# Embedding and attention stages in one program, with VectorE's order and the sends of the slots moved

**Trace summary.** The page is one execution under the profiler, slowest core; times in us unless marked ns, Lnnn a source line. Parts: engine busy times, 40 slices in busy tenths (PEclk is TensorE's granted clock), DMA queues, the critical chain, the costliest instruction groups (busy, mean ns, idle before and its releaser), DMA issues. The chain is left out here.

```text
span 1547.6 us, 36119 instructions
## 1 busy us (share of the span) xinstructions
PE 1169.6 (76%) x11349; PEld 931.6 (60%) x11350; DVE 909.5 (59%) x2612; ACT 863.9 (56%) x1738; POOL 898.2 (58%) x1188
## 2 busy tenths in 40 slices
PE   1788888888478988888888899820789888988700
PEld 0566766666356767666667677620678777777600
DVE  2677777777346888878788788631122222222277
ACT  1565666666267878777778787510343434434355
POOL 5656666663413578887878887676235344343523
PEclk9999999999799999999999999955799999999955
DMA  5766667664100111111111111100353554435299
GB/s 163 222 212 200 223 208 224 207 208 138 69 1 29 43 57 50 50 54 69 42 39 38 37 35 39 37 33 18 97 171 114 177 168 163 149 102 181 77 321 330
DMA packets 112474, 185.56 MB, mean 120 GB/s; under 512 B 17287, under 2 KB 80310, under 8 KB 110256
## 3 DMA queue, kind: packets, MB, share of 16 engines
q1 hardware_dynamic: 87952, 134.75, 26.4%
q0 software_dynamic: 24352, 48.72, 10.1%
HBM read 92.00 MB, written 87.88 MB: 116 GB/s over the span
## 5 line engine op out<-in xcount | busy, mean ns | idle before, releaser
L604 POOL DMA_INDIRECT slots<-b_rows,b_sidx x256 | 259.3, 1013 | 75.6 <-issue 73.2
L1295 POOL DMA_INDIRECT back<-c_yl,c_dl x101 | 98.2, 972 | 159.1 <-DVE c_yl L1257 134.4
L1223 ACT ACTIVATE c_ht<-c_ph,c_b 128x128 f32<-128x128 f32 x256 | 73.2, 369 | 168.7 <-PE c_ph L1179 168.7
L909 DVE TENSOR_REDUCE b_mxp<-b_s 128x16 f32<-128x2048 f32 x64 | 146.8, 2293 | 34.9 <-PE b_s L638 34.9
L222 POOL DMA_INDIRECT a_emb<-in_table,a_ids x128 | 133.4, 1042 | 40.8 <-issue 36.3
L795 ACT ACTIVATE b_et<-b_s 128x2048 f32<-128x2048 f32 x64 | 119.3, 1864 | 5.2 <-PE b_s L653 5.2
L1215 ACT ACTIVATE c_htl<-c_ph,c_b 128x384 f32<-128x384 f32 (+2 forms) x132 | 75.9, 588 | 55.6 <-PE c_ph L1153 52.5
L653 PE MATMUL b_s<-b_qa,b_kp 32*128 32x128 f32 x2048 | 76.8, 287 | 38.7 <-DVE b_mxp L909 38.5
L1153 PE MATMUL c_ph<-c_xtl,w 128*128 128x384 f32 (+2 forms) x264 | 92.5, 501 | 16.0 <-DVE c_xtl L1248 15.2
L1295 POOL DMA_INDIRECT back<-c_y,c_d x64 | 62.1, 971 | 63.5 <-DVE c_y L1271 49.6
L653 PEld LDWEIGHTS b_s<-b_qa,b_kp 32*128 32x128 f32 x2048 | 64.5, 190 | 56.5 <-DVE b_mxp L909 55.3
(11 more groups left out here) (171 smaller groups left out, 3205.0 us busy)
## 6 DMA issues: line engine op xcount, KB each, us to landing
w<-in_w SPq DMA_DIRECT2D x64, 576.0 KB
slots<-a_zrow SPq DMA_DIRECT2D x64, 528.0 KB, 4.2
back<-b_zeros SPq DMA_DIRECT2D x16, 1024.0 KB, 3.9
d_got<-back SPq DMA_DIRECT2D x32, 512.0 KB, 5.8
out<-d_res POOLq DMA_DIRECT2D x32, 256.0 KB, 5.5
a_prev<-a_emb SPq DMA_DIRECT2D x32, 224.0 KB
a_next<-a_emb SPq DMA_DIRECT2D x32, 224.0 KB
c_x<-slots SPq DMA_DIRECT2D x64, 66.0 KB, 3.6
```

Of the source, the lines that this page charges most:

```text
L604: nc_g.indirect_dma_start(ins["slots"], bass.IndirectOffsetOnAxis(ap=sidx[d8 % 2][:, 2 * t + kk:2 * t + kk + 1], axis=0), rows[d8][:, t, k ...
L909: V.tensor_reduce(mxp[:, 16:16 + 4 * P].rearrange("p (k r z) -> p r k z", k=4, z=32)[:, :, :, 0], p_s[:].rearrange("p (r k j) -> p r k j", ...
L1223: nc.scalar.activation(ht0[b % 2][:, ch, :], p_h[b % 2][:, ch * P:(ch + 1) * P], ACT.Gelu_apprx_tanh, bias=b1[:, bass.ds(e * FC + ch, 1)]) ...
L1295: nc.gpsimd.indirect_dma_start(ins["back"], bass.IndirectOffsetOnAxis(ap=index, axis=0), rows, None, bounds_check=2 * TOKENS - 1, oob_is_e ...
```

**Starting point.**

| what | value |
|---|---|
| time, median of 3 (lowest, highest) | 1546.52 us (1545.54, 1547.53) |
| the profiled execution: its time, its span in the trace | 1549.54 us, 1547.6 us |
| last residual sum of the embedding stage (VectorE), start | 401.24 us |
| first instruction of the attention stage (GpSimd) | 402.24 us |
| first send to the slots, last send, start | 528.67 us, 1072.21 us |
| first instruction of the expert stage | 1080.75 us |
| busy over the whole span: TensorE, VectorE, ScalarE, GpSimd | 76%, 59%, 56%, 58% |

**Reference program.**

```python
h = tok_ref(x, conv_w)                 # out[b,t] = sum_k W[:, x[b,t+k-1], k], zero outside
h = h + attn_ref(layernorm(h))         # below
h = h + ffn_ref(layernorm(h))          # below

def attn_ref(x):
    normed = layernorm(x, g, b)
    v, gate = split(silu(normed @ Wh + bh), 2)
    Z = silu(normed @ Wqk + bqk)
    q, k = Z * gamma[0] + beta[0], Z * gamma[1] + beta[1]
    A = square(relu(q @ k.T / seq_len))
    return ((A @ v) * gate) @ Wo + bo + x

def ffn_ref(x):
    x1 = layernorm(x, g1, b1)
    x = x + softmax_attention(x1 @ wq, x1 @ wk, x1 @ wv, heads=8) @ wo
    x2 = layernorm(x, g2, b2)
    gate_v, gate_i = top_k(softmax(x2 @ wr), 2)        # 64 experts, gates normalised
    pos = number of earlier tokens with the same expert; keep = pos < C
    buf[expert, pos] = x2                              # the slots
    y = gelu(buf @ w1 + b1) @ w2 + b2                  # per expert
    return x + sum over the two of y[expert, pos] * gate * keep
```

**Modification.** The bodies of `phase1` become functions that a new `front` calls together with the attention stage's, in one program block. Each engine goes through the 37 steps of the embedding; in each of the last four it also does one of the first four steps of the attention, behind its embedding piece; then come the attention's other steps. Buffers that steps 0 to 2 of the attention need are kept beside the embedding's (with one bank of their own), the others take the embedding's place once its last sum is done, and so do the experts' first weights. Of the attention's constants a few are made in step 1, the rest on GpSimd in its step 4; the zeros for `back` are made there too. Second, VectorE's order in an embedding step: the additions of the taps and the statistics stand right behind the gated products, where they had been the last piece. Third, the sends of a group are issued seven steps behind the head and no longer eight, and the slot indices of all groups have room of their own, so that the wait of VectorE for earlier sends falls away.

```diff
@@ phase1 becomes embedding(): it returns one body per engine; the bodies are as before, but for VectorE @@
+    def vector(dve):
+        V = nc.vector
+        V.memset(zrow[:], 0.0).then_inc(zero_made, 1)
+        dve.wait_ge(zero_made, 1)
+        V.memset(zrow[:, :, P:P + 1].bitcast(I32), NOWHERE).then_inc(zero_made, 1)
+        dve.wait_ge(loaded, 16 * LOADS)
+
+        def body(i):
+            def on(l):
+                return 0 <= i - l < GROUPS
+
+            k1, a = i - 1, (i - 1) % 2
+            g, b = i - 3, (i - 3) % 2
+            w = i - 4
+            x = i - 5
+            if on(3):
+                dve.wait_ge(nt_ps, g + 1)
+                after(dve, v_ps, 2 * (g - 1))
+                V.tensor_scalar(nt[b][:], b_n[:], s.vec[:, C_LNG:C_LNG + 1], s.vec[:, C_LNB:C_LNB + 1],
+                                ALU.mult, ALU.add).then_inc(nt_done, 1)
+            if on(5):
+                after(dve, o_ps, x)
+                for ch, bk in enumerate((b_vt0, b_vt1)):
+                    dve.wait_ge(vt_ps, 2 * x + 1 + ch)
+                    V.tensor_tensor(vg[:, ch, :], bk[:], gate[x % 3][:, ch, :], ALU.mult).then_inc(vg_done, 1)
+            if on(1):
+
+                dve.wait_ge(emb_in[k1 % 3], 16 * G * (k1 // 3 + 1))
+                dve.wait_ge(shifted[a], SHIFTS * 16 * (k1 // 2 + 1))
+                after(dve, n_done, k1 - 1)
+                after(dve, hu_done, k1 - 1)
+                V.tensor_tensor(h0[a][:], prev[a][:], emb[k1 % 3][:, :, P:2 * P], ALU.add).then_inc(half_done, 1)
+                dve.wait_ge(half_done, k1 + 1)
+                V.tensor_tensor(h0[a][:], h0[a][:], next_[a][:], ALU.add).then_inc(h0_done, 1)
+                dve.wait_ge(h0_done, k1 + 1)
+                after(dve, mv_done, G * k1)
+                after(dve, rs_done, 2 * (k1 - 1))
+                for t in range(G):
+                    V.bn_stats(bn[:, t, :], h0[a][:, t, :]).then_inc(bn_done, 1)
+                for t in range(G):
+                    dve.wait_ge(bn_done, G * k1 + t + 1)
+                    V.bn_aggr(mv[a][:, t, :], bn[:, t, :]).then_inc(mv_done, 1)
+            if on(3):
+                dve.wait_ge(z_done, g + 1)
+                after(dve, sim_ps, g - 1)
+                for dst, ga, be in ((q, C_GA0, C_BE0), (k, C_GA1, C_BE1)):
+                    V.tensor_scalar(dst[b][:], z[b][:], s.vec[:, ga:ga + 1], s.vec[:, be:be + 1],
+                                    ALU.mult, ALU.add).then_inc(qk_done, 1)
+            if on(4):
+
+                dve.wait_ge(sim_ps, w + 1)
+                after(dve, at_done, w)
+                V.tensor_scalar(r[:], b_s[:], 0.0, 1.0 / P, ALU.max, ALU.mult).then_inc(r_done, 1)
+            if on(3):
+                dve.wait_ge(hu_done, g + 1)
+                V.tensor_tensor(seqs(g), seqs(g), bo[:].rearrange("p (t n) -> p t n", t=1).to_broadcast([P, G, P]),
+                                ALU.add).then_inc(hb_done, 1)
+            if on(5):
+
+                dve.wait_ge(o_ps, x + 1)
+                dve.wait_ge(hb_done, x + 1)
+                V.tensor_tensor(seqs(x), b_o[:].rearrange("p (t n) -> p t n", t=G), seqs(x), ALU.add).then_inc(h1_done, 1)
+            if on(3):
+                for half, bk in enumerate((b_y, b_x)):
+                    dve.wait_ge(v_ps, 2 * g + 1 + half)
+                    after(dve, v_done, 2 * (g - 1) + 1 + half)
+                    V.tensor_tensor(
+                        vpre[:, 2 * half:2 * half + 2, :], bk[:].rearrange("p (j n) -> p j n", j=2),
+                        bv[:].rearrange("p (j n) -> p j n", j=1).to_broadcast([P, 2, 2 * P]),
+                        ALU.add).then_inc(vb_done, 1)
+
+        return body
+def in_turn_of(emb, steps, over):
+    def in_turn(first, second):
+
+        for i in range(emb.steps):
+            first(i)
+            if i >= emb.steps - over:
+                second(i - emb.steps + over)
+        for i in range(over, steps):
+            second(i)
+    return in_turn
+
+
+def front(nc, s, ins, held):
...
+    own_bank = ExitStack()
+    b_x = own_bank.enter_context(nc.psum_tensor("b_x", [P, 512], F32))
+    with ExitStack() as embed_place:
+        emb = embedding(nc, s, ins, embed_place, held)
+    s.w12 = [held.enter_context(nc.sbuf_tensor(f"w12_{i}", [P, 2 * FF + P], F32)) for i in range(4)]
+    with ExitStack() as place:
         zeros = sb("zeros", [P, BACK_PART])
...
-        sidx = several("sidx", [P, G * 2], I32)
+        sidx = sb("sidx", [P, SEQS * 2], I32)
...
-        LAG = 8
+        EARLY, MADE = 3, 15
+        OVER = 4
+        LAG = 7
...
+                first_loads, embed = emb.sync(sp)
+                first_loads()
                 for dst, src in ((wq, "wq"), (wk, "wk"), (wv, "wv"), (wo, "wo"), (wr, "wr")):
                     sp.dma_start(dst[:], ins[src]).then_inc(loaded, 16)
+                embed()
+
+                sp.wait_ge(emb.h1_done, GROUPS)
                 for e, (buf, done) in enumerate(zip(s.w12, s.w_loaded)):
                     sp.dma_start(buf[:], ins["w12"][e:e + 1].rearrange("a p f -> p (a f)")).then_inc(done, 16)
                 sp.wait_ge(loaded, 16 * LOADS)
...
+                def early_constants():
+                    for b in range(2):
+                        make(nc_g.memset(vone[b][:], 1.0))
+
+                def late_constants():
+
+                    pool.wait_ge(emb.h1_done, GROUPS)
+                    pool.wait_ge(emb.zeroed, 16 * E)
+                    nc_g.memset(zeros[:], 0.0).then_inc(zeros_made, 1)
+                    make(nc_g.memset(before_f[:], 1.0))
+                    make(nc_g.memset(ones[:], 1.0))
+                    make(nc_g.iota(iota_e[:], pattern=[[1, E]], base=0, channel_multiplier=0))
+                    make(nc_g.iota(payload[:].rearrange("p s k -> p (s k)"), pattern=[[2 * P, SEQS], [1, 2]], base=0,
+                                   channel_multiplier=2))
+                    for b in range(4):
+                        make(nc_g.memset(rows[b][:], 0.0))
+                    make(nc_g.memset(base[:], 0.0))
+                    pool.wait_ge(made, made_n[0])
+                    make(nc_g.affine_select(out=before_f[:], in_=before_f[:], compare_op=ALU.is_gt, fill=0.0, base=0,
+                                            pattern=[[1, P]], channel_multiplier=-1))
+                    make(nc_g.tensor_copy(iota_f[:], iota_e[:]))
+                    pool.wait_ge(made, made_n[0])
+                    make(nc_g.tensor_copy(before[:], before_f[:]))
+                    pool.wait_ge(made, made_n[0])
+
...
+                    if i == 1:
+                        early_constants()
+                    if i == 4:
+                        late_constants()
...
-                    if on(8):
+                    if on(7):
...
                                     ins["slots"],
-                                    bass.IndirectOffsetOnAxis(ap=sidx[d8 % 2][:, 2 * t + kk:2 * t + kk + 1], axis=0),
-                                    rows[d8][:, t, kk, :], None, bounds_check=SLOTS - 1,
-                                    oob_is_err=False).then_inc(scattered[d8], 16)
-
-                every_group(body, LAG)
+                                    bass.IndirectOffsetOnAxis(ap=sidx[:, 2 * (z * G + t) + kk:2 * (z * G + t) + kk + 1], axis=0),
+                                    rows[d7][:, t, kk, :], None, bounds_check=SLOTS - 1,
+                                    oob_is_err=False).then_inc(scattered[d7], 16)
+
+                in_turn(embed, body)
...
@@ tensor @@
+                    if i == 2:
+                        pe.wait_ge(loaded, 16 * LOADS)
+                    if i == 3:
+
+                        pe.wait_ge(emb.r_done, GROUPS)
+                        pe.wait_ge(emb.vb_done, 2 * GROUPS)
+                    if i == 5:
+                        pe.wait_ge(emb.h1_done, GROUPS)
+                    if i == 7:
+                        pe.wait_ge(made, MADE)
...
@@ scalar @@
+                    if i == 2:
+                        act.wait_ge(sided, 6)
+                        act.wait_ge(made, EARLY)
+                    if i == 3:
+
+                        act.wait_ge(emb.h1_done, GROUPS)
+                        act.wait_ge(emb.zeroed, 16 * E)
+                    if i == 6:
+                        act.wait_ge(made, MADE)
...
@@ vector @@
-                V.memset(zeros[:], 0.0).then_inc(zeros_made, 1)
-                dve.wait_ge(made, s.made2)
...
+                    if i == 3:
+
+                        dve.wait_ge(emb.h1_done, GROUPS)
+                        dve.wait_ge(emb.zeroed, 16 * E)
+                        V.memset(mxp[:], 0.0).then_inc(mxp_made, 1)
+                        dve.wait_ge(mxp_made, 1)
+                    if i == 7:
+                        dve.wait_ge(made, MADE)
...
-                        if on(9):
-                            dve.wait_ge(scattered[(ph - 9) % 4], (quad + (ph - 9) // 4 + 1) * (16 * SCATTERS))
```

(117 more changed lines are left out.)

485 lines of the change are left out of this document (204 added, 281 removed).

**Estimate beforehand.** It took a 10.4 us loop through ScalarE to bound embedding steps and GpSimd to set the attention stage from the first send; 23 + 17 + 20 = 60 us off 1546.5 gave 1486.5, forecast as 1487, range 1468 to 1512.

**After the run.** The kernel now needs 3.0% less time.

The changed kernel takes 1502.51 us (median of 4 runs, 1498.52 to 1504.35) against 1547.03 us (4 runs, 1545.54 to 1552.18) for the kernel before: a ratio of 0.9697, with a 95% interval of 0.9673 to 0.9721. It is faster by 44.5 us where 60 were forecast; the time lies within the forecast range.

The account below looks back on a forecast made before the run.

Parts of the forecast that it names:

- VectorE's new order: Embedding stage: additions and statistics moved behind the gated products cut a step from 11.24 to 10.5 us, saving 23 us.
- the seam: Between embedding and attention: first three attention steps run before the last residual sum at 401.9, saving about 17 us.
- the sends: Attention stage: sends begin one step earlier and VectorE's wait for landed sends goes, saving 20 us.
- the transfers: Embedding step: gathers and shifts, left under 1 us to spare, raise the step from 10.4 to 10.5 us.
- a loop through ScalarE: Embedding step: the longest loop, normalised rows to `nt`, q, second product, moved block and back, 10.4 us.
- its strongest way to end slower: Embedding additions catch unlanded shifted rows, steps 12.5 us, +40; seam hold-up doubles, sends slow scores: 1555 us; slower 0.03.
- Two rivals: From the gathers-ahead experiment: DMA capacity or GpSimd's work limits embedding steps near 10.9 us, 1495 to 1505 us; no chance given.
- the drain: What the embedding has left after its last full step; the overlap was to hold it up some 8 us.
- at the head: Attention stage, around the first send: sends one step earlier remove GpSimd's idle time there, about 10 us.
- in the tail: End of the sends: VectorE's 7.5 us wait and GpSimd's waits of over 2 us per step go, about 10 us.

**Why the forecast of 60 us came out at 44.5.**

The time before was 1547.03 us and after 1502.51. The forecast said 1487, in the range 1468 to 1512, as a sum of three parts: 23 us from VectorE's new order, 17 at the seam, 20 from the sends. The gain as measured is mainly that of the sends and the seam, 25 and 17 us by the marks in the traces; the step that failed is the first term, for which 23 us were forecast and under 5 came. In that term the transfers were priced at 0.1 us a step, and they cost about 1.0: the steps came to 10.99 us on average where 10.0 were possible.

**VectorE's new order.** The forecast said that a loop through ScalarE would set the embedding step at 10.4 us, and that the transfers, with under 1 us to spare, would cost 0.1 us more: 10.5 instead of 11.24. The first half was right in its path and 0.4 us too long: where no transfer held it, the step came to 10.0 us, and the rows of one such step show the loop:

```profile
270.51 0.81 DVE L343 TENSOR_SCALAR a_nt<-a_bank,vec 128x512 f32<-128x512 f32 x1 [0.37 <-PE a_bank L233]
...
275.42 0.51 DVE L371 TENSOR_SCALAR a_q<-a_z,vec 128x512 f32<-128x512 f32 x1
...
278.12 1.64 ACT L308 ACTIVATE a_n<-a_h,a_rs 128x128 f32<-128x128 f32 x4
...
280.51 0.81 DVE L343 TENSOR_SCALAR a_nt<-a_bank,vec 128x512 f32<-128x512 f32 x1 [0.37 <-PE a_bank L233]
```

From `nt` to q it takes 4.91 us (the forecast's pieces: 4.9), from q to the end of the normalised rows 4.34 (4.50), from there to the next `nt` 0.75 (1.0). The second half failed. A loop over two steps goes through GpSimd and the DMA engines, and it became the limit. In the changed kernel's timeline a long pass of it reads:

```profile
262.90 0.69 DVE L356 TENSOR_TENSOR a_h<-a_prev,a_emb 128x512 f32<-128x512 f32 x1 [0.84 <-DMA a_next<-a_emb]
...
265.60 0.42 POOL L195 TENSOR_SCALAR a_ve<-a_mv 128x4 f32<-128x4 f32 x1 [1.14 <-DVE a_mv L366]
...
266.83 2.29 POOL L200 TENSOR_TENSOR a_rs<-a_ve,expo 128x8 f32<-128x8 f32 x1
...
269.94 1.16 POOL L212 DMA_INDIRECT a_emb<-in_table,a_ids  x1 [0.34 <-issue]
...
274.03 1.16 POOL L212 DMA_INDIRECT a_emb<-in_table,a_ids  x1 [0.30 <-issue]
...
279.42 0.66 SPq L170 DMA_DIRECT2D a_prev<-a_emb  x1
...
281.73 0.92 SPq L171 DMA_DIRECT2D a_next<-a_emb  x1
...
285.84 0.69 DVE L356 TENSOR_TENSOR a_h<-a_prev,a_emb 128x512 f32<-128x512 f32 x1 [2.85 <-DMA a_next<-a_emb]
```

From the additions to GpSimd's arithmetic it takes 2.70 us; the arithmetic up to the first gather 4.34; four gathers 5.25; until they have landed and the first shift goes out 4.23; the four shifts' issue 2.31 up to the last; and until that has landed 4.11. The sum is 22.94 us, for which two steps of 10.0 leave 20.0: VectorE waits 2.85 us ahead of the additions, and the two steps take 22.94. On average two steps took 21.98. In the kernel before, two steps of 11.24 left 22.48, and the transfers were ready when VectorE came: it started the additions 4.7 us or more after the last shift's issue, mostly 5.2 to 6.5, where in the changed kernel a landing for which it waited took 3.1 to 4.1 us in all cases but one, which took 5.5. It had no wait on them in any steady step, and so the trace of before did not show the length of the loop as a wait. It had to be added up, piece by piece, from the timeline. And the loop did not keep its length: added up from the same pieces, each by its mean in both traces from the 6th step on and the last landing at 3.7 us (the mean of those that the changed kernel waited for), it comes to an estimated 20.5 us in the kernel before, which two steps of 10.4 would just have held, and 21.9 in the changed one. Of the difference, the landing of the gathers gives 0.7 us (3.4 against 2.8), GpSimd's arithmetic up to the first gather 0.5 (4.3 against 3.8) and the four gathers 0.2. The forecast had named rows caught before they land as its strongest way to end slower, with steps of 12.5 us; that came in part, with single steps of up to 13.5.

Four runs bear this out. With the order alone put back the kernel took 1505.03 us, 2.5 more than with it and not clear of the scatter, its steps 11.24 us. With the gathers issued ahead of GpSimd's arithmetic, which takes 2.70 and 4.34 us out of the loop, it took 1469.04 us (ratio 0.9485, 0.9445 to 0.9525), the waits for shifted rows vanished from the steady steps and these were 10.0 us each. With the gathers ahead but the old order it took 1500.93 us, steps 11.24. So the new order is worth about 32 us (1500.93 to 1469.04) where the transfers keep up, more than the 23 forecast, and about 2.5 where they do not. Early gathers alone, with the old order, were worth 4 us (1505.03 to 1500.93), which is not clear of the scatter either. And with SyncE's writes of zeros to the slots, which run beside the gathers in each step, taken out of the first half of the stage, the landing of the gathers fell from 3.4 to 2.4 us and the mean step there from 10.86 to 10.28 us; doubled in the second half, they came with steps of 12.5 us, at a granted clock of 0.90 for 1.00 in the first half. Two rivals fall: that the DMA engines could not carry more than the 0.68 they were busy, since with the gathers ahead they were 0.77 busy, at 239 instead of 217 GB/s; and that GpSimd's own work set the step, since that work stayed the same there. It is the time to landing in the loop that cost, and that time grows with the load.

On the landing time, the Trainium skill (DMA: Bandwidth & Descriptors, Latency and other measured facts) says that the latency of an access to HBM rises from 0.2 us on average to 2 us at high load. The run with the zero writes moved agrees in direction: the landing of the gathers took 2.1 to 3.1 us without them and mostly 4.3 to 6.8 us with twice as many.

**The seam.** Forecast: the first three attention steps done ahead of the last residual sum, the drain held up by 8 us, 17 saved. Measured: the first scores come 35.7 us after the 33rd step's `nt` and no longer 53.0, so 17.3 us, with a hold-up of 9.2. With no attention step among those of the embedding, but still in one block, the scores came 44.8 us after it and the kernel took 1515.08 us: half of the gain is the overlap, half is that no block end and no constants stand ahead of the attention's first step (these two were not taken apart). The forecast put all of it down to the overlap, which was wrong in attribution and did not change the sum. In the total the overlap is worth 12.6 us by the medians and 8.1 by the spans of the profiled executions.

**The sends.** Forecast: 10 us at the head and 10 in the tail. With the sends as before the change the kernel took 1526.03 us (ratio 0.9843, 0.9801 to 0.9885), so they are worth 23.5 us. By the trace the first send came 14.7 us earlier, 4.7 more than forecast for the head, and the stretch from the first to the last send was 10.4 us shorter; 6.8 of these stand in the last eight groups, the tail proper, and 3.5 ahead of it. The mechanism was right on both sides: GpSimd sets this stage from the first send on, so an earlier first send counts in full, and in the tail VectorE's wait of 7.5 us for landed sends is gone, and with it GpSimd's of over 2 us in each step.

**The rest.** From the first load of the experts to the end the changed kernel took 2.2 us longer, 469.1 us against 466.9. In the six altered kernels this stretch, which none of them changes, took 462.3 to 475.3 us, so it shows nothing of the change.

**What to carry to other kernels.**

Before a piece is moved to an earlier place in an engine's sequence, add up the loop that feeds it, transfers with their landing included, and divide by the number of steps that it spans: that a trace shows no wait there says only that the loop is shorter than the step as it is now. A transfer that needs nothing of an engine's arithmetic, only a free buffer, is to be issued ahead of that arithmetic; here that swap raised the worth of the same new order from about 2.5 us to 32. Two changes can each be worth next to nothing alone when each takes away one of two nearly equal limits. After both, the next limit is near: with the gathers issued first and the new order, TensorE was busy for 96% of the stretch from 100 to 320 us, with a wait of 0.4 us in a step for ScalarE's normalised rows.

**What the runs showed of the hardware.**

GpSimd's arithmetic and VectorE's held each other up. GpSimd's power function (the instruction that makes the inverse deviations) took 1675 ns in the median before and 2292 ns after, 0.62 us more, and the difference is about the 0.68 us of VectorE's sum of `h_all` and the bias, which now falls into it. The kernel before, the changed kernel, and the changed kernel with VectorE's order alone put back (least, median and greatest duration in ns, then first and last start):

```profile
L210 POOL TENSOR_TENSOR a_rs<-a_ve,expo x32: 1666/1675/1679, 27.3 to 375.7; 128x8 f32<-128x8 f32 x32
```

```profile
L200 POOL TENSOR_TENSOR a_rs<-a_ve,expo x32: 1674/2292/2298, 27.7 to 366.1; 128x8 f32<-128x8 f32 x32
```

```profile
L200 POOL TENSOR_TENSOR a_rs<-a_ve,expo x32: 1666/1675/1681, 27.9 to 373.8; 128x8 f32<-128x8 f32 x32
```

So the longer power goes with VectorE's order and not with the merged program. In three of the 29 steps of the changed kernel in which the sum starts 0.07 to 0.08 us behind the power, the power took 1.68 us all the same; why is open. In the step where GpSimd set a buffer to a constant, a multiplication of VectorE that otherwise takes 0.54 us took 2.20:

```profile
383.50 2.20 DVE L371 TENSOR_SCALAR a_k<-a_z,vec 128x512 f32<-128x512 f32 x1
383.59 1.84 POOL L557 MEMSET b_vone<- 128x1024 f32 x2
```

With no attention step among those of the embedding, so that this setting no longer falls there, that multiplication took 0.54 us in every step.

The Trainium skill (SBUF — State Buffer, Who interferes with whom) says that a VectorE instruction with two inputs in SBUF contends with a GpSimd instruction that reads SBUF. It also says that a VectorE instruction in a 2-port mode, which a `tensor_scalar` can enter, contends with GpSimd, whoever issues first holding the shared ports for the whole instruction and the other being blocked in full. The rows agree as to the pairs: in the first case VectorE's instruction is a sum of two tiles in SBUF, in the second a scalar operation from SBUF to SBUF against a write. As to who waits the rows do not bear it out: in both cases the one that took longer started first by its recorded start, by 0.08 us (266.83 and 266.91) and 0.09 us (383.50 and 383.59), margins too small to tell the order of issue. By the timelines GpSimd's arithmetic took 4.01 us from its first instruction to the end of its last (265.60 to 269.61), where it had taken 3.63 before (251.22 to 254.85), so the loop of 22.9 us is longer by some 0.4 us for it.
